# Moving the variance's subtraction from VectorE to GpSimd in an attention stage's layer norm

## The chip, the cores and the metric

The kernel runs on one core of one Trainium2 chip. Its engines are TensorE (PE in the profile, its weight loads PEld), VectorE (DVE), ScalarE (ACT), GpSimd (POOL) and SyncE (SP), which here issues the transfers. The metric is the device time of one execution in microseconds.

## The reference

The input is x of 4 images, 384 channels, 128 x 128 pixels, in float32. Two layers are computed. The first normalises x in groups of channels, then applies the channel attention below, and adds x. The second is a depthwise 7 x 7 convolution with weights that depend on the image. Only the first layer matters here, and of it the part down to the depthwise convolutions:

```python
mu = jnp.mean(x, axis=1, keepdims=True)
var = jnp.mean(jnp.square(x - mu), axis=1, keepdims=True)
x_norm = (x - mu) / jnp.sqrt(var + EPS_LN) * w[None, :, None, None] + b[None, :, None, None]
q = _dwconv3x3(_conv1x1(x_norm, wq), dwq)
k = _dwconv3x3(_conv1x1(x_norm, wk), dwk)
v = _dwconv3x3(_conv1x1(x_norm, wv), dwv)
```

The mean and the variance of a pixel run over its 384 channels. EPS_LN is 1e-5.

## The kernel before, in words

The kernel goes through three stages. A first stage computes, for each image, the layer norm, the 1 x 1 convolutions to q, k and v, their 3 x 3 depthwise convolutions, and the products of q with k. A second stage applies the attention to v. After all four images a last stage computes the second layer. In the profile the first stage of the first image lies at about 125 to 1240 us, and those of the others follow behind the second stages.

In the first stage an image is cut into 16 blocks (NB) of 8 rows, 1024 pixels. The 384 channels are three groups of 128 partitions, and q, k and v together nine chunks (M9) of 128 channels. Each block is worked on as follows; every engine has its own program, written out by hand, and semaphores tie them together. A Fori loop holds two blocks; the first and the last blocks of an image are written out.

- **Statistics, one block ahead.** ScalarE writes the group-normalised input and its square (`make_y`, line 724). TensorE sums both over the channels (`stats`, line 1013) into PSUM, as a tile of 128 x 128 in which a pixel's sums stand on several partitions. ScalarE's `copy_stats` copies the mean of the squares to `sqm` (line 731) and squares the mean into `mu2` (line 732). VectorE's `invert` computes `var = (sqm + EPS_LN) - mu2` (line 1331) and its reciprocal (line 1334). ScalarE takes the root (`root`, line 736), TensorE spreads it (`spread`, line 1022), ScalarE copies it to `rs` (line 741), and GpSimd multiplies the input with it (`normalise`, line 633), in two halves.
- **Tiles.** TensorE makes 18 tiles of 128 x 512 (`u_tile`, line 1031), two for each chunk, in two PSUM banks by turns. ScalarE evicts each to `ubuf` (`evict_u`, line 760); ahead of that it copies two rows of the block before (line 756).
- **Depthwise taps.** A chunk has a centre tap and eight others. VectorE computes seven chunks: ScalarE writes the centre tap to PSUM (`centre`, line 771), and VectorE adds the eight taps (`tap`, line 1355), four of a chunk by turns with four of the next. Two chunks' PSUM areas are used by turns, so that a centre waits until the chunk two ahead of it is done (`chunk_done`). GpSimd computes the other two chunks (`chunk`): centre and two taps by itself (lines 645 and 656), six products by ScalarE (`product`, line 782), and eight additions (line 662). The product for an addition is requested when an earlier addition has freed its buffer.
- **Turning.** TensorE transposes finished rows of q and k (line 1044), ScalarE copies them (line 808), and TensorE accumulates the products of q with k (line 1051). ScalarE also squares q and k (`square`, line 794).

The places in ScalarE's and TensorE's order are given by the tile number t. For each t, ScalarE evicts tile t first, then does what stands at t: centres at t = 5, 8, 10, 13 and 15 (the sixth and the seventh at t = 0 and 2 of the next block), `copy_stats` at t = 10, `root` at t = 12, copies to `rs` at t = 13 and 15. GpSimd's product for z = 6 (the seventh addition) stands at t = 10 too, behind `copy_stats`; that for z = 7 at t = 11. VectorE's `invert` for the next block stands in the third of its seven chunks, between two taps. The last block of an image prepares no next one, and the first block of an image is prepared ahead of the loop.

Of the kernel before, what the change touches and what calls it, by code (L numbers as in the profile page):

```python
# [9 lines left out]
ALU = mybir.AluOpType  # L10
ACT = mybir.ActivationFunctionType
# [3 lines left out]
B, C, H, W = 4, 384, 128, 128  # L15
# [4 lines left out]
HEAD = C // HEADS  # L20
EPS_GN = 1e-5
EPS_LN = 1e-5
EPS_NORM = 1e-12
EPS_NX = 1e-6

RB = 8
NB = H // RB
# [60 lines left out]
def build(nc, x, w_qkv, dw_qkv, chans, w_avg, w_max, w_mix_ch,  # L88
# [3 lines left out]
    with ctx:  # L92
        def sb(name, shape):
            return ctx.enter_context(nc.sbuf_tensor(name, shape, F32))

        def sem(name):
            return ctx.enter_context(nc.semaphore(name))
# [4 lines left out]
        ps = ctx.enter_context(nc.psum_tensor("ps", [P, 8, 512], F32))  # L102
# [7 lines left out]
        eps_gn = sb("eps_gn", [P, 1])  # L110
# [14 lines left out]
        mu2 = sb("mu2", [P, W])  # L125
        sqm = sb("sqm", [P, W])
        var = sb("var", [P, W])
# [116 lines left out]
        passed = sem("passed")  # L244
# [18 lines left out]
        stats_copied = sem("stats_copied")  # L263
        var_ready = sem("var_ready")
# [93 lines left out]
        def rows_of(i):  # L358
            return (1 if i == 0 else 0), RB
# [4 lines left out]
        def blocks(eng, b, head, body):  # L364
            for i in range(head):
                body(b * NB + i, i, i % 2, b * (NB // 2) + i // 2, i)
            with eng.Fori(0, (NB - 2 - head) // 2) as k:
                for odd in range(2):
                    body(b * NB + k * 2 + (head + odd), None, odd, b * (NB // 2) + k + head // 2, k * 2 + (head + odd))
            for i in (NB - 2, NB - 1):  # L370
                body(b * NB + i, i, i % 2, b * (NB // 2) + i // 2, i)
# [6 lines left out]
        def pool_count(n, c):  # L378
            return n * (len(POOL_CHUNKS) * POOL_OPS) + (POOL_OPS * (c + 1) + 2)
# [16 lines left out]
        def supergroups(eng, body, ahead=False):  # L396
            with eng.Fori(0, NSG // 2 - ahead) as k:
                for par in range(2):
                    body(k * 2 + par, par, k, False)
            if ahead:  # L400
                for par in range(2):
                    body(NSG - 2 + par, par, NSG // 2 - 1, par == 1)
# [5 lines left out]
        def images(eng, body):  # L408
            with eng.Fori(0, B - 1) as b:
                body(b, False)  # L410
            body(B - 1, True)
# [206 lines left out]
        @block.gpsimd  # L618
        def _(pool):
            nc.gpsimd.memset(ones[:], 1.0).then_inc(const_set, 1)  # L620
            nc.gpsimd.memset(mean_c[:], 1.0 / C).then_inc(const_set, 1)
            nc.gpsimd.memset(zrow[:], 0.0)
            nc.gpsimd.memset(zero1[:], 0.0).then_inc(const_set, 1)
            nc.gpsimd.memset(eps_gn[:], EPS_GN).then_inc(const_set, 1)

            nc.gpsimd.memset(ubuf, 0.0).then_inc(const_set, 1)
            pool.sem_inc(pool_step, 2)

            def normalise(n, odd, j):

                pool.wait_ge(rs_copied, n * 2 + (j + 1))
                px = xin[:, odd, :, TILE * j:TILE * (j + 1)]
                nc.gpsimd.tensor_tensor(px, px, rs[:, TILE * j:TILE * (j + 1)].unsqueeze(1).broadcast_to([P, G, TILE]),  # L633
                                        ALU.mult).then_inc(xn_ready, 1)

            def chunk(n, i, c, between={}):

                m = POOL_CHUNKS[c]
                r0, r1 = rows_of(i)
                acc = accv[:, m // 3, r0 * W:r1 * W].rearrange("p (r w) -> p r w", w=W)  # L640
                done = pool_count(n, c) - POOL_OPS
                pool.wait_ge(u_evicted, n * U_TILES + (HALVES * (ORDER.index(m) + 1) + 2))
                pool.wait_ge(v_stored[m // 3], n * 16 + 16)
                pool.sem_inc(passed, 1)
                nc.gpsimd.tensor_scalar(acc, ubuf[:, m, r0 + 1:r1 + 1, 1:W + 1], dw[:, m, 4:5], None, ALU.mult
                                        ).then_inc(pool_step, 1)
                step = 1
                for z in range(NT):
                    dy, dx = TAPS[z]
                    part = prod[:, 2 if z < POOL_OWN else z % 2, r0 * W:r1 * W].rearrange("p (r w) -> p r w", w=W)  # L650
                    if z < POOL_OWN:
                        if z > 0:

                            pool.wait_ge(pool_step, done + step)
                            pool.sem_inc(passed, 1)
                        nc.gpsimd.tensor_scalar(part, ubuf[:, m, r0 + dy:r1 + dy, dx:dx + W],  # L656
                                                dw[:, m, 3 * dy + dx:3 * dy + dx + 1], None, ALU.mult).then_inc(pool_step, 1)
                        step += 1
                    else:
                        pool.wait_ge(prod_ready, n * (2 * ACT_PRODS) + (c * ACT_PRODS + z - POOL_OWN + 1))  # L660
                    pool.wait_ge(pool_step, done + step)
                    nc.gpsimd.tensor_tensor(acc, acc, part, ALU.add).then_inc(pool_step, 1)  # L662
                    step += 1
                    if z in between:
                        between[z]()
                assert step == POOL_OPS

            def image(b, last_image):
                for j in range(HALVES):
                    normalise(b * NB, 0, j)  # L670

                def first(n, i, odd, half, idx):
                    chunk(n, i, 0)
                    chunk(n, i, 1, {} if i == NB - 1 else {0: lambda: normalise(n + 1, 1 - odd, 0),
                                                            1: lambda: normalise(n + 1, 1 - odd, 1)})

                blocks(pool, b, 2, first)

            images(pool, image)

            pool.wait_ge(batch_done, B)
            nc.gpsimd.memset(xw, 0.0).then_inc(pads_zero, 1)
            nc.gpsimd.memset(y, 0.0).then_inc(pads_zero, 1)

            def units(m, par, half, last):
                for k in range(UNITS):
                    s = (par * UNITS + k) % 2
                    n = CG * B * XP
                    flat = [t[:, s].rearrange("p a x -> p (a x)") for t in (y, s2, s4)]

                    pool.wait_ge(yw_ready, m * UNITS + (k + 1))
                    pool.sem_inc(passed, 1)
                    nc.gpsimd.tensor_tensor(flat[1][:, 0:n - 1], flat[0][:, 0:n - 1], flat[0][:, 1:n], ALU.add).then_inc(pair_ready, 1)  # L693
                    pool.wait_ge(pair_ready, m * UNITS + (k + 1))
                    pool.sem_inc(passed, 1)
                    nc.gpsimd.tensor_tensor(flat[2][:, 0:n - 3], flat[1][:, 0:n - 3], flat[1][:, 2:n - 1], ALU.add).then_inc(quad_ready, 1)  # L696

            supergroups(pool, units)
# [3 lines left out]
        def _(act):  # L702
            A = nc.scalar.activation
# [24 lines left out]

            def copy_stats(n):
                act.wait_ge(stat_ready, n + 1)  # L730
                A(sqm[:], ps[:, 6, W:2 * W], ACT.Copy)
                A(mu2[:], ps[:, 6, 0:W], ACT.Square, bias=zero1[:, 0:1]).then_inc(stats_copied, 1)

            def root(n):
# [78 lines left out]
            def image(b, last_image):  # L813
                act.wait_ge(cur_set, b + 1)
                make_y(b * NB, 0, b * (NB // 2))
                copy_stats(b * NB)
                root(b * NB)
                for j in range(HALVES):
# [451 lines left out]
        def _(dve):  # L1270
            V = nc.vector
# [55 lines left out]
            group_norm(1, gn_r[:], gn_nb[:], then)  # L1327

            def invert(n):
                dve.wait_ge(stats_copied, n + 1)  # L1330
                V.scalar_tensor_tensor(out=var[:], in0=sqm[:], scalar=EPS_LN, in1=mu2[:], op0=ALU.add, op1=ALU.subtract  # L1331
                                       ).then_inc(var_ready, 1)
                dve.wait_ge(var_ready, n + 1)
                V.reciprocal(rvar, var[:]).then_inc(rvar_ready, 1)

            def tap(n, i, odd, d, z, after):
# [22 lines left out]
            def image(b, last_image):  # L1359
# [42 lines left out]
                def thus(ins):  # L1402
                    step[0] += 1
                    ins.then_inc(small, 1)
                    dve.wait_ge(small, b * SMALL + step[0])
# [7 lines left out]
                dve.wait_ge(nroot_ready, b + 1)  # L1413
                thus(V.tensor_scalar(norm[:], norm[:], EPS_NORM, None, ALU.max))
                thus(V.reciprocal(rnorm[:], norm[:]))
# [248 lines left out]
```

## Time and profile before

| what | value |
|---|---|
| median of 3 runs | 8223.87 us (8220.47 to 8225.1) |
| the profiled execution's own time | 8229.14 us |
| its span in the profile | 8227.2 us |
| VectorE busy | 7103.3 us (86%) |
| TensorE busy, matmul | 6936.2 us (84%) |
| GpSimd busy | 4909.6 us (60%) |
| ScalarE busy | 4897.2 us (60%) |

The busy times are sums over the span of one profiled execution, all stages together, so an engine with 60% can be full in one stage and idle in another. A wait counts as idle, and so does the issuing of transfers. The profiled execution stands for the kernel: its time is within 0.1% of the median.

### The profile page before, as it was taken

The page shows a single profiled execution, that of the slowest core. Times are in us where ns is not written, and L with a number is a line of the kernel's source. Part 1 is how long each engine was busy: PE and PEld are TensorE (multiplying, and loading weights), DVE is VectorE, ACT ScalarE, POOL GpSimd, SP SyncE. Part 2 cuts the span into 40 slices and gives each one's busy share as a digit, 9 for nine tenths or more (in the row PEclk, how much of TensorE's full clock was granted, in tenths as well). Part 3 has the DMA queues.
Part 4 walks back from the last instruction along what each step waited for, and adds up shares of the span by engine and source line. Part 5 has one row for each costly group of instructions (what it writes and reads, how often), then busy time and mean ns, then how long its engine had stood idle before and what let it go on. Part 6 is the DMA issues. An engine that isn't in the chain of part 4 may idle for free.

```text
span 8227.2 us, 175082 instructions
## 1 busy us (share of the span) xinstructions
PE 6936.2 (84%) x61474; PEld 3754.7 (46%) x61474; DVE 7103.3 (86%) x6148; ACT 4897.2 (60%) x7937; POOL 4909.6 (60%) x1788
## 2 busy tenths in 40 slices
PE   4989897979989897998997979998988777777777
PEld 2555454445555444455554445555544443333433
DVE  5999997979999987999997979999968677677776
ACT  2777774457777743777775447777743444444433
POOL 3888881058888700888883038888800555555545
PEclk7999998989999998999998989999989888888888
DMA  4111105911111187111112931111056555555555
GB/s 164 46 39 46 44 39 171 301 68 47 42 43 46 43 266 227 42 46 46 39 46 96 311 127 44 47 44 40 37 167 207 136 144 148 140 144 148 142 144 136
DMA packets 658331, 874.35 MB, mean 106 GB/s; under 512 B 48944, under 2 KB 444208, under 8 KB 641328
## 3 DMA queue, kind: packets, MB, share of 16 engines
q1 hardware_dynamic: 602288, 839.73, 32.5%
q10 hardware_dynamic: 55296, 25.19, 1.2%
q8 instruction: 404, 6.62, 0.3%
q14 instruction: 343, 2.81, 0.1%
HBM read 562.74 MB, written 301.99 MB: 105 GB/s over the span
## 4 chain that ended last, share of the span: by engine, by line
issue 47%; DVE 20%; SPq 16%; PE 11%; ACT 2%; POOL 2%; DMA 1%; DVEq 1%; ACTq 0%; POOLq 0%
SPq L611 13%; DVE ps L1355 13%; PE ps L1031 4%; PE ps L1157 3%; SPq L586 3%; DVE arena L1355 2%; PE ps L1044 1%; PE ps L1051 1%; DVE arena L1474 1%; DVE var L1331 1%; DMA arena<-x_scratch 1%; DVE arena L1480 1%; ACT ps L771 1%; DVE arena L1487 1%; POOL arena L662 1%
## 5 line engine op out<-in xcount | busy, mean ns | idle before, releaser
L1355 DVE SCALAR_TENSOR_TENSOR ps<-arena,dw,ps 128x1024 f32<-128x1024 f32 (+1 forms) x3136 | 3803.0, 1275 | 208.3 <-ACT ps L771 191.6
L1031 PE MATMUL ps<-arena 128*128 128x512 f32 x6912 | 3179.5, 601 | 68.7 <-ACT arena L760 54.7
L662 POOL TENSOR_TENSOR arena<-arena 128x1024 f32<-128x1024 f32 (+1 forms) x1024 | 2405.4, 2349 | 633.8 <-ACT arena L782 576.9
L1031 PEld LDWEIGHTS ps<-arena 128*128 128x128 f32 x6912 | 1262.2, 193 | 1332.4 <-issue 1224.1
L1236 PE MATMUL ps<-arena 32*26 32x512 f32 x34560 | 1362.0, 672 | 445.4 <-DVE arena L1566 283.3
L951 ACT ACTIVATE arena<-arena 128x128 f32<-128x128 f32 x1920 | 753.0, 482 | 1027.6 <-DMA arena<-x_scratch 924.7
L633 POOL TENSOR_TENSOR arena<-arena 128x1536 f32<-128x1536 f32 x128 | 440.4, 3442 | 1390.9 <-ACT arena L741 1390.9
L1236 PEld LDWEIGHTS ps<-arena 32*26 32x26 f32 x34560 | 702.3, 103 | 1105.1 <-issue 900.7
L1157 PE MATMUL ps<-arena 128*128 128x512 f32 x2304 | 1052.3, 603 | 5.5 <-ACT arena L893 5.5
L760 ACT ACTIVATE arena<-ps,bias_u 128x512 f32<-128x512 f32 x1152 | 780.5, 678 | 358.3 <-PE ps L1031 357.9
L782 ACT ACTIVATE arena<-arena,dw 128x1024 f32<-128x1024 f32 (+1 forms) x768 | 872.4, 1136 | 158.4 <-POOL arena L662 158.1
L693 POOL TENSOR_TENSOR arena<-arena 128x2143 f32<-128x2143 f32 x120 | 468.6, 3905 | 821.2 <-ACT arena L951 821.2
L1044 PE MATMUL ps<-ident,arena 128*128 128x128 f32 x3048 | 484.0, 283 | 325.2 <-ACT arena L808 218.0
L771 ACT ACTIVATE ps<-arena,dw 128x1024 f32<-128x1024 f32 (+1 forms) x448 | 498.1, 1112 | 426.3 <-DVE arena L1355 426.3
L656 POOL TENSOR_SCALAR arena<-arena,dw 128x1024 f32<-128x1024 f32 (+1 forms) x256 | 722.8, 2823 | 14.0 <-POOL arena L662 14.0
L1044 PEld LDWEIGHTS ps<-ident,arena 128*128 128x128 f32 x3048 | 376.0, 144 | 749.2 <-issue 315.0
L1563 DVE TENSOR_TENSOR arena<-arena 128x2139 f32<-128x2139 f32 x120 | 358.1, 2984 | 333.6 <-POOL arena L696 333.6
L1157 PEld LDWEIGHTS ps<-arena 128*128 128x128 f32 x2304 | 422.8, 192 | 470.5 <-issue 469.1
L1355 DVE SCALAR_TENSOR_TENSOR arena<-arena,dw,ps 128x1024 f32<-128x1024 f32 (+1 forms) x448 | 567.4, 1266 | 0.4
L1051 PE MATMUL ps<-arena 128*128 128x144 f32 (+1 forms) x3072 | 540.4, 316 | 13.0 <-ACT arena L808 10.6
L696 POOL TENSOR_TENSOR arena<-arena 128x2141 f32<-128x2141 f32 x120 | 502.1, 4184 | 21.4 <-POOL arena L693 21.4
L1051 PEld LDWEIGHTS ps<-arena 128*128 128x128 f32 x3072 | 483.3, 203 | 47.1 <-ACT arena L808 30.0
(142 smaller groups left out, 6593.5 us busy)
## 6 DMA issues: line engine op xcount, KB each, us to landing
arena<-in_x SPq DMA_DIRECT2D x224, 768.0 KB, 5.7
arena<-in_x SPq DMA_DIRECT2D x64, 1536.0 KB, 6.3
arena<-v_scratch SPq DMA_DIRECT2D x128, 768.0 KB, 6.6
x_scratch<-arena SPq DMA_DIRECT2D x384, 256.0 KB, 3.3
v_scratch<-arena SPq DMA_DIRECT2D x180, 512.0 KB, 2.6
arena<-x_scratch SPq DMA_DIRECT2D x288, 256.0 KB
out<-arena SPq DMA_DIRECT2D x1152, 52.0 KB
arena<-in_toep SPq DMA_DIRECT2D x96, 364.0 KB, 6.4
```

What stands on the lines that cost most here:

```text
L611: sp.dma_start(dst, src).then_inc(og_stored[k], 16)
L656: nc.gpsimd.tensor_scalar(part, ubuf[:, m, r0 + dy:r1 + dy, dx:dx + W], dw[:, m, 3 * dy + dx:3 * dy + dx + 1], None, ALU.mult).then_inc(po ...
L662: nc.gpsimd.tensor_tensor(acc, acc, part, ALU.add).then_inc(pool_step, 1)
L760: A(ubuf[:, m, 2 + ROWS_T * j:2 + ROWS_T * (j + 1), 1:W + 1], ps[:, 4 + t % 2, :].rearrange("p (r w) -> p r w", w=W), ACT.Identity, bias=b ...
L782: A(prod[:, z % 2, r0 * W:r1 * W].rearrange("p (r w) -> p r w", w=W), ubuf[:, m, r0 + dy:r1 + dy, dx:dx + W], ACT.Copy, scale=dw[:, m, 3 * ...
L951: ins = A(y[:, s, B * c + b, PAD:PAD + W], xw[:, k, B * c + b, :], ACT.Identity, bias=bias, scale=scale)
L1031: ins = mm(ps[:, 4 + t % 2, :], wc[:, k, P * m:P * (m + 1)], xin[:, odd, k, TILE * j:TILE * (j + 1)], start=(k == 0), stop=(k == G - 1))
L1044: ins = pe.transpose(ps[:, 6, P * (x - xs[0]):P * (x - xs[0] + 1)], accs[:, odd, 2 * g + q, W * r:W * (r + 1)], ident[:])
L1051: ins = mm(ps[:, 7, WOFF[a]:WOFF[a] + hi - lo], qT[:, 0, P * a:P * (a + 1)], qT[:, 1, lo:hi], start=(start and a == 0), stop=stop, skip_gr ...
L1157: ins = mm(ps[:, s + a, :], at[:, k, P * a:P * (a + 1)], vin[:, j, k], start=(k == 0), stop=(k == G - 1))
L1236: ins = mm(ps[WIN_Y * c:WIN_Y * c + OUT_Y, bank + r, :].rearrange("p (b w) -> p b w", b=B), weights(r, c), moving(r, c), start=start, stop ...
L1355: V.scalar_tensor_tensor(out=dst if last else acc, in0=ubuf[:, m, r0 + dy:r1 + dy, dx:dx + W], scalar=dw[:, m, 3 * dy + dx:3 * dy + dx + 1 ...
```

## The change

GpSimd gets a function `variance` that waits for ScalarE's two copies and subtracts `mu2` from `sqm`; `var_ready` is now signalled there. It stands ahead of the loop for an image's first block, and for each further block between the sixth and the seventh of GpSimd's additions in its first chunk (`between`, z = 5). ScalarE's copy to `sqm` becomes an Identity with a bias of 1e-5 (the tile `eps_gn`), so that the epsilon is in `sqm` already. VectorE's `invert` keeps the reciprocal alone and waits for `var_ready`. An increment of the semaphore `passed`, on which nobody waits, stands beside both waits.

```diff
+assert EPS_LN == EPS_GN
...
+            def variance(n):
+
+                pool.wait_ge(stats_copied, n + 1)
+                pool.sem_inc(passed, 1)
+                nc.gpsimd.tensor_tensor(var[:], sqm[:], mu2[:], ALU.subtract).then_inc(var_ready, 1)
+
...
             def image(b, last_image):
+                variance(b * NB)
                 for j in range(HALVES):
                     normalise(b * NB, 0, j)
 
                 def first(n, i, odd, half, idx):
-                    chunk(n, i, 0)
+                    chunk(n, i, 0, {} if i == NB - 1 else {5: lambda: variance(n + 1)})
...
             def copy_stats(n):
                 act.wait_ge(stat_ready, n + 1)
-                A(sqm[:], ps[:, 6, W:2 * W], ACT.Copy)
+                A(sqm[:], ps[:, 6, W:2 * W], ACT.Identity, bias=eps_gn[:, 0:1])
                 A(mu2[:], ps[:, 6, 0:W], ACT.Square, bias=zero1[:, 0:1]).then_inc(stats_copied, 1)
...
             def invert(n):
-                dve.wait_ge(stats_copied, n + 1)
-                V.scalar_tensor_tensor(out=var[:], in0=sqm[:], scalar=EPS_LN, in1=mu2[:], op0=ALU.add, op1=ALU.subtract
-                                       ).then_inc(var_ready, 1)
                 dve.wait_ge(var_ready, n + 1)
+                dve.sem_inc(passed, 1)
                 V.reciprocal(rvar, var[:]).then_inc(rvar_ready, 1)
```

## Rows read from the trace of the kernel before

**Rows 1.** VectorE's waits, 240 to 1215 us: total us, times, longest us.
```profile
DVE ps L1355 <- ACT ps L771: 20.1, 10, 5.9
```

**Rows 2.** Groups by line and shape: count, busy us, mean ns, idle time before.
```profile
L662 POOL TENSOR_TENSOR arena<-arena 128x1024 f32<-128x1024 f32 x960 | 2271.5, 2366 | 586.1 <-ACT arena L782 533.3
...
L760 ACT ACTIVATE arena<-ps,bias_u 128x512 f32<-128x512 f32 x1152 | 780.5, 678 | 358.3 <-PE ps L1031 357.9
...
L662 POOL TENSOR_TENSOR arena<-arena 128x896 f32<-128x896 f32 x64 | 133.9, 2092 | 47.7 <-ACT arena L782 43.6
...
L741 ACT ACTIVATE arena<-ps 128x512 f32<-128x512 f32 x128 | 74.1, 579 | 16.0 <-PE ps L1022 16.0
L1331 DVE SCALAR_TENSOR_TENSOR var<-sqm,mu 128x128 f32<-128x128 f32 x64 | 66.2, 1035 | 50.2 <-ACT mu L732 50.2
```

**Rows 3.** Tile var, its first instruction: shortest, median and longest in ns.
```profile
L1331 DVE SCALAR_TENSOR_TENSOR var<-sqm,mu x64: 292/1131/2087, 132.1 to 5874.8; 128x128 f32<-128x128 f32 x64
```

**Rows 4.** Line 1331 by stretch: length, VectorE's busy us (instructions), granted clock, transfers.
```profile
125.00:200.00 75.00, 0.89 (x2) 0.90 0.07 27
200.00:260.00 60.00, 0.34 (x1) 0.94 0.06 25
...
330.00:400.00 70.00, 1.13 (x1) 1.00 0.12 46
```

**Rows 5.** VectorE's timeline, 820 to 980 us: start, length, instruction, [idle before].
```profile
885.33 1.14 DVE L1331 SCALAR_TENSOR_TENSOR var<-sqm,mu 128x128 f32<-128x128 f32 x1
886.50 0.95 DVE L1334 RECIPROCAL std<-var 128x128 f32<-128x128 f32 x1
...
888.49 1.27 DVE L1355 SCALAR_TENSOR_TENSOR arena<-arena,dw,ps 128x1024 f32<-128x1024 f32 x1
889.67 8.57 DVE L1355 SCALAR_TENSOR_TENSOR ps<-arena,dw,ps 128x1024 f32<-128x1024 f32 x7
...
912.14 6.06 DVE L1355 SCALAR_TENSOR_TENSOR ps<-arena,dw,ps 128x1024 f32<-128x1024 f32 x5 [0.53 <-ACT ps L771]
```

**Rows 6.** ScalarE's timeline, 820 to 980 us.
```profile
849.24 1.12 ACT L771 ACTIVATE ps<-arena,dw 128x1024 f32<-128x1024 f32 x1 [2.85 <-DVE arena L1355]
...
872.46 1.15 ACT L782 ACTIVATE arena<-arena,dw 128x1024 f32<-128x1024 f32 x1 [2.34 <-POOL arena L662]
...
879.37 0.36 ACT L732 ACTIVATE mu<-ps,zero 128x128 f32<-128x128 f32 x1
...
881.56 0.69 ACT L760 ACTIVATE arena<-ps,bias_u 128x512 f32<-128x512 f32 x1 [0.79 <-PE ps L1031]
...
887.49 0.40 ACT L736 ACTIVATE rstd<-std,zero 128x128 f32<-128x128 f32 x1 [0.90 <-DVE std L1334]
...
888.93 0.67 ACT L760 ACTIVATE arena<-ps,bias_u 128x512 f32<-128x512 f32 x1
889.79 1.12 ACT L771 ACTIVATE ps<-arena,dw 128x1024 f32<-128x1024 f32 x1 [0.19 <-DVE arena L1355]
```

**Rows 7.** GpSimd's timeline, 820 to 980 us.
```profile
851.58 4.82 POOL L662 TENSOR_TENSOR arena<-arena 128x1024 f32<-128x1024 f32 x2 [3.71 <-ACT arena L782]
...
867.63 12.16 POOL L662 TENSOR_TENSOR arena<-arena 128x1024 f32<-128x1024 f32 x5
880.93 2.36 POOL L662 TENSOR_TENSOR arena<-arena 128x1024 f32<-128x1024 f32 x1 [1.14 <-ACT arena L782]
883.95 2.36 POOL L662 TENSOR_TENSOR arena<-arena 128x1024 f32<-128x1024 f32 x1 [0.67 <-ACT arena L782]
```

**Rows 8.** TensorE's timeline, 841 to 902 us.
```profile
875.92 2.83 PE L1013 MATMUL ps<-arena,to_row 128*32 128x128 f32 x96 [1.70 <-ACT arena L808]
...
885.63 2.74 PE L1031 MATMUL ps<-arena 128*128 128x512 f32 x6
...
901.14 0.80 PE L1044 MATMUL ps<-ident,arena 128*128 128x128 f32 x4 [2.01 <-ACT arena L741]
```

**Rows 9.** Busy us by stretch, all engines (PE, PEld, DVE, ACT, POOL), granted clock.
```profile
901.00:904.00 3.00, 2.86 (x11) 2.54 (x12) 3.00 (x3) 2.69 (x6) 3.00 (x2) 0.59 0.00 0
```

## The prediction

> **What bounds the kernel now.** I read the page's engine table first, where VectorE is the busiest engine, but that is an average over three stages, and the change sits in the first alone. So next come the waits of VectorE in the middle of that stage, then the groups by line and shape, then one block (820 to 980 us) engine by engine in the timeline. In 975 us of the stage VectorE waits 20.1 us, ten times, and always for a centre that ScalarE writes [rows 1]: the sixth of a block, such as the 0.53 us ahead of 912.14 [rows 5]. Otherwise it goes through its taps without a gap. So what VectorE stops doing there is a gain, as far as the others can follow. That "as far" is the whole question, and the timelines of ScalarE, GpSimd and TensorE answer it.
>
> **What is removed.** The subtraction of line 1331 costs VectorE 66.2 us in 64 executions [rows 2]. For 128 elements its length is strange: 0.292 us at best, 1.131 us in the median [rows 3]. Two rows tell why. It starts at 885.33 and ends at 886.47, and the GpSimd addition that had begun at 883.95 ends at 886.31, just before it [rows 5, 7]: it waited for GpSimd's instruction to end. With the start of the reciprocal at 886.50 the place costs VectorE 886.50 - 885.33 = 1.17 us in a block. In the first block of an image it takes 0.89 less the 0.29 of the image's start, 0.60 us; in the second 0.34; from the third on 1.13 [rows 4]. With 0.03 us to the reciprocal these are 0.63, 0.37 and 1.16 to 1.17 us. An image has 15 such places in its 16 blocks (the last block prepares none): one of each of the first two kinds and 13 of the third, so 13 x 4 = 52 of the third in all. Taken whole that would be 66.2 - 4 x 0.29 = 65.0 us, and with 60 x 0.03 some 66.8 us.
>
> **What is added.** On GpSimd one subtraction of 128x128. No row has that size there. The nearest are additions of 1024 and 896 elements, 2.366 and 2.092 us [rows 2]: 0.274 us for 128 elements more. Down to 128 that gives 2.092 - 6 x 0.274 = 0.45 us, which I take; the bounds are 0.27 (the elements alone) and 2.09 (the shortest that the trace shows). Does it lie on a path? The squared mean is written at 879.37 + 0.36 = 879.73 [rows 6]; the five additions from 867.63 end at 879.79, and the next starts at 880.93 after 1.14 us of waiting for ScalarE's product [rows 7]. The new subtraction stands in exactly that gap: 0.45 us from some 879.9, done at about 880.4. The gap is no accident of this block. In ScalarE's program the product for the seventh addition stands behind the two copies, so GpSimd has to sit out that product of some 1.1 us anyway. At 2.09 us the seventh addition would come about 1 us late; the 0.67 us of waiting ahead of 883.95 [rows 7] takes up most of it. So on GpSimd I cost it at nothing in the 60 blocks, and without that cover at 0.45 us each.
>
> VectorE's wait moves from the copies to the subtraction. Behind it in VectorE's queue stand the reciprocal and all later taps. The variance is there at about 880.4, VectorE comes at 885.33: 4.9 us of margin, so nothing. The two semaphore increments ride beside running work.
>
> ScalarE's copy becomes an Identity with a bias. Between such forms rows 2 show 0.678 against 0.579 us at 512 elements, so 0 to 0.1 us, and I take 0.1. It moves the squared mean to 879.83; the next eviction waits 0.79 us for TensorE ahead of 881.56 [rows 6] and covers it. No group of the view by line puts a table load at the first stage's lines, where both functions already run.
>
> At the four image starts nothing covers it: the chain there is copy, subtraction, reciprocal, root, spread. 0.1 for the bias, 0.45 instead of 0.29 for the subtraction, and one more engine crossed, some 0.05 us, make 0.3 us each, 1.2 us in all (bounds: nothing, and 4 x 2.0 = 8 us).
>
> **A rule that speaks against it.** GpSimd's 0.45 us is worked out from rows 2 and VectorE's 0.292 us without a neighbour is in rows 3, a ratio of 1.5. The Trainium skill (GPSIMD Engine Reference, section 4.1, Engine selection) says to keep elementwise work on VectorE because GpSimd takes about twice as long with two inputs. By that ratio the subtraction would take an estimated 0.58 us, and the image starts would lose 0.5 us more in total, 8184.2 in place of 8183.7. The rule compares the engines alone; here VectorE pays 1.13 us beside a busy GpSimd.
>
> **How much of the 1.17 us gets through.** After the reciprocal VectorE finishes a chunk at 888.49 + 1.27 = 889.76, ScalarE writes the fourth centre from 889.79, and VectorE can begin the next chunk only behind that [rows 5, 6]. With the change the chunk is done at 888.59 and the centre could start at 888.62. Can ScalarE? Three things stand ahead of it: the root (which waited 0.90 us for the reciprocal ahead of 887.49, so that wait goes), a square, and the eviction of 888.93, which waits for the tile that TensorE makes from 885.63 [rows 6, 8]. That tile takes 2.74 us and is done at 888.37. So the eviction starts at 888.40 at the earliest, 0.53 us earlier than now, and the centre 0.67 us later, at 889.07: 0.72 us earlier than 889.79, not 1.17.
>
> Would that tile come earlier? I follow it back. TensorE runs without a gap from the statistics at 875.92, which waited 1.70 us for ScalarE [rows 8]. ScalarE had been held until 872.46 by a GpSimd addition, 2.34 us [rows 6]. GpSimd had run without a stop since 851.58, where it had waited 3.71 us for a product [rows 7], and that product stands behind the centre of 849.24, which had waited 2.85 us for VectorE [rows 6]. From 849.24 to the tile's end are 39.1 us in which the removed instruction does not occur. This leg keeps its length, and it becomes the path: VectorE, ScalarE, GpSimd, ScalarE, TensorE, ScalarE, VectorE. VectorE will wait about 0.45 us at the fourth centre. Behind the centre all follows VectorE again: the next centre now has room, and TensorE waits 2.01 us for ScalarE at 901.14 [rows 8], of which about 1.3 are left.
>
> **The sum.** 52 x 0.72 = 37.4 us; the first two blocks, whose gain is below 0.72, in full: 4 x (0.63 + 0.37) = 4.0; less 1.2 at the starts: 40.2 us. The profiled execution took 8229.14 us, of which the span is 8227.2; it becomes 8188.9. The median of the runs is 5.3 us below the profiled one, so there 8223.9 - 40.2 = 8183.7. From no change a measurement of this kernel can tell about 0.2%, 16.4 us.
>
> **The rivals.** *All of it comes through.* 66.8 - 1.2 = 65.6 us, 8158. For it: VectorE is the only engine without slack. Against: the leg of 39.1 us, whose every link shows a wait for the link before. It needs a tile 0.45 us earlier than the rows allow. Chance 0.17.
>
> *The short waits at the sixth centre go as well.* TensorE's granted clock is 0.59 in the 3 us from 901 [rows 9], after the idle 2.01 us, and the wait of 0.53 at 912.14 follows. With 1.3 us idle it may stay at full speed; before, it also stayed there behind equally long gaps, so I don't count on it. If half of the ten waits of rows 1 are of this kind, five in an image, that is 4 x 5 x 0.53 = 10.6 us more, 8173. Chance 0.13.
>
> *It does nothing, or a little.* Another of ScalarE's waits, or the seventh addition at 2 us and more, gives back most of it: gains of 0 to 16 us, 8208 to 8224 (chance 0.08), or 16 to 28 us (chance 0.08).
>
> *Slower: the clock falls in the tiles that now set the path.* TensorE's run from 875.92 starts behind 1.70 us of idling [rows 8], and today any lateness up to 0.5 us there is free. If the clock fell there as it does at 901, 3 us at 0.59 would hold the tile up by 3 x 0.41 = 1.2 us [rows 9], and each block would come out 1.2 - 0.72 = 0.5 us longer, some 30 us in all, 8254. It decides from falls in 6 of 10 blocks on. Against: the change does not lengthen the idling ahead of it. Chance 0.04.
>
> *VectorE waits for GpSimd's subtraction.* By the mechanism, GpSimd reaches its place late and the reciprocal and all taps behind it stand still. It needs GpSimd 4.9 us late in a block; each further us costs 60, so 6 us late gives 60 - 40 = 20 us more, 8244. Against: the 1.14 us gap in every block by the order of ScalarE's program. Chance 0.02. This is where the Trainium skill's rule on GpSimd's speed, cited above, would bite.
>
> **How the numbers follow.** The forecast, 8172 to 8196 (0.60 to 0.95 us a block), has 0.48, centre 8183.7. Faster by over 0.2% is 0.48 + 0.17 + 0.13 + 0.08 = 0.86; within 0.2% 0.08; slower 0.06. A range from 8153 to 8205 takes in the forecast, the waits that go and most of the full gain.
>
> **What the next profile would show.** Right: line 1331 gone; a GpSimd subtraction of about 0.45 us between the sixth and seventh addition, with the seventh no later; the reciprocal still 0.95 us; a new group of waits of VectorE for ScalarE's centre, 0.4 to 0.5 us each, just behind the reciprocal; ScalarE's eviction there waiting for TensorE instead of the root waiting for VectorE. Wrong: no such wait (then the full gain), a VectorE wait ahead of the reciprocal, or a lower granted clock in the statistics and the tiles behind them.

## The result

The kernel after takes 8137.2 us (median of 5 runs, 8131.0 to 8138.4) against 8223.9 (5 runs, 8217.6 to 8225.6): a ratio of 0.9895, interval 0.9881 to 0.9908, or 86.7 us less. The forecast was 8183.7 with a range from 8153 to 8205: right in its direction, but less than half of the gain, and the time lies below the range. The two rivals that would have given more came true together, and the waits that the second was about fell by twice its price.

The profiled execution's span is 8136.3 us against 8227.2. First the tile of the variance in the kernel after, its instructions (shortest, median and longest in ns) and who waited for it:

```profile
L641 POOL TENSOR_TENSOR var<-sqm,mu x64: 455/458/463, 132.2 to 5780.0; 128x128 f32<-128x128 f32 x64
...
who waited for it (us, times):
  DVE std L1340: 54.7, 4
```

GpSimd's subtraction takes 0.458 us (forecast 0.45), and VectorE waits for it only at the four image starts. Then GpSimd's timeline in one middle block, to be laid beside [rows 7]:

```profile
855.52 12.16 POOL L669 TENSOR_TENSOR arena<-arena 128x1024 f32<-128x1024 f32 x5
867.90 0.46 POOL L641 TENSOR_TENSOR var<-sqm,mu 128x128 f32<-128x128 f32 x1 [0.22 <-ACT mu L740]
868.91 2.37 POOL L669 TENSOR_TENSOR arena<-arena 128x1024 f32<-128x1024 f32 x1 [0.56 <-ACT arena L790]
871.85 2.37 POOL L669 TENSOR_TENSOR arena<-arena 128x1024 f32<-128x1024 f32 x1 [0.57 <-ACT arena L790]
```

The subtraction lies in the gap; the seventh addition still waits 0.56 us for its product. VectorE's timeline in the same block, beside [rows 5]:

```profile
829.78 6.06 DVE L1361 SCALAR_TENSOR_TENSOR ps<-arena,dw,ps 128x1024 f32<-128x1024 f32 x5 [3.60 <-ACT ps L779]
...
873.22 0.95 DVE L1340 RECIPROCAL std<-var 128x128 f32<-128x128 f32 x1
...
875.20 1.27 DVE L1361 SCALAR_TENSOR_TENSOR arena<-arena,dw,ps 128x1024 f32<-128x1024 f32 x1
876.38 8.57 DVE L1361 SCALAR_TENSOR_TENSOR ps<-arena,dw,ps 128x1024 f32<-128x1024 f32 x7
...
941.67 0.95 DVE L1340 RECIPROCAL std<-var 128x128 f32<-128x128 f32 x1
```

From reciprocal to reciprocal there are 941.67 - 873.22 = 68.45 us. Before, the reciprocals stood 70.25 us apart in blocks like the one shown, and about 69.62 us in those without the short wait at the sixth centre. One pair of each, the second from 886.50 [rows 5] on:

```profile
600.27 0.95 DVE L1334 RECIPROCAL std<-var 128x128 f32<-128x128 f32 x1
669.88 0.95 DVE L1334 RECIPROCAL std<-var 128x128 f32<-128x128 f32 x1
...
956.75 0.95 DVE L1334 RECIPROCAL std<-var 128x128 f32<-128x128 f32 x1
```

So the whole 1.17 us comes through (69.62 to 68.45), and where that wait stood another 0.63. No wait follows the reciprocal. ScalarE in this block, beside [rows 6]:

```profile
837.13 1.12 ACT L779 ACTIVATE ps<-arena,dw 128x1024 f32<-128x1024 f32 x1 [2.85 <-DVE arena L1361]
...
874.38 0.39 ACT L744 ACTIVATE rstd<-std,zero 128x128 f32<-128x128 f32 x1
...
876.30 0.69 ACT L768 ACTIVATE arena<-ps,bias_u 128x512 f32<-128x512 f32 x1 [0.40 <-PE ps L1039]
876.89 1.11 ACT L779 ACTIVATE ps<-arena,dw 128x1024 f32<-128x1024 f32 x1
```

Here the leg of the forecast, the chain of 39.1 us that was to set the path, is to be seen. The root no longer waits, the eviction waits 0.40 us for TensorE's tile, and the fourth centre starts 876.89 - 837.13 = 39.76 us after the centre at 837.13 from which that chain is counted (forecast 39.83, before 40.55). ScalarE really is late with that centre, by about 0.4 us. VectorE doesn't wait for it. TensorE's turn, beside [rows 8], waits 0.83 us and no longer 2.01, and the granted clock behind it, beside [rows 9], stays at full speed:

```profile
887.86 0.66 PE L1052 MATMUL ps<-ident,arena 128*128 128x128 f32 x4 [0.83 <-ACT arena L749]
```

```profile
887.00:890.00 3.00, 2.17 (x13) 1.69 (x13) 2.96 (x4) 2.98 (x6) 2.92 (x2) 1.00 0.00 0
890.00:894.00 4.00, 4.00 (x14) 2.01 (x13) 4.00 (x4) 2.49 (x5) 4.00 (x2) 1.00 0.16 38
```

VectorE's waits for centres from 240 to 1215 us, beside [rows 1], then over the whole span, after and before:

```profile
DVE ps L1361 <- ACT ps L779: 16.6, 5, 4.1
```

```profile
DVE ps L1361 <- ACT ps L779: 169.8, 26, 26.3
```

```profile
DVE ps L1355 <- ACT ps L771: 191.6, 48, 26.3
```

In the middle of the stage what is left are waits like the 3.60 us at 829.78, four in an image, and one of 1.6 us at 251 us. Most of the rest over the span are about 28 us at each image's start, which the change leaves as they were.

### The profile page after: what moved, and what is told of

Its sections match the earlier page's. It is cut to its first block, busy times and chain, and to the rows that moved or that the text cites. A ratio compares the mean times of both kernels' runs of the same rounds, so it can differ in the third digit from the quotient of the medians.

```text
span 8136.3 us, 175270 instructions
## 1 busy us (share of the span) xinstructions
PE 6893.9 (85%) x61474; PEld 3731.1 (46%) x61474; DVE 7036.4 (86%) x6084; ACT 4899.9 (60%) x7937; POOL 4936.8 (61%) x1852
## 4 chain that ended last, share of the span: by engine, by line
issue 40%; DVE 25%; SPq 18%; PE 12%; ACT 2%; POOL 1%; DVEq 1%; DMA 1%; ACTq 0%; POOLq 0%
SPq L612 14%; DVE ps L1361 13%; PE ps L1165 4%; PE ps L1039 3%; SPq L587 3%; DVE arena L1480 2%; DVE arena L1361 2%; DVE arena L1486 2%; DVE arena L1493 2%; DVE arena L1471 2%; PE ps L1052 1%; DVE rstd L1465 1%; PE ps L1059 1%; POOL arena L669 1%; SPq L576 1%
## 5 line engine op out<-in xcount | busy, mean ns | idle before, releaser
L1361 DVE SCALAR_TENSOR_TENSOR ps<-arena,dw,ps 128x1024 f32<-128x1024 f32 (+1 forms) x3136 | 3800.9, 1275 | 186.5 <-ACT ps L779 169.8
L1039 PEld LDWEIGHTS ps<-arena 128*128 128x128 f32 x6912 | 1251.2, 191 | 1337.5 <-issue 1214.1
L641 POOL TENSOR_TENSOR var<-sqm,mu 128x128 f32<-128x128 f32 x64 | 29.3, 459 | 1395.6 <-ACT mu L740 1395.6
L1165 PEld LDWEIGHTS ps<-arena 128*128 128x128 f32 x2304 | 421.8, 192 | 470.2 <-issue 468.7
L1059 PE MATMUL ps<-arena 128*128 128x144 f32 (+1 forms) x3072 | 522.1, 308 | 8.3 <-ACT arena L816 6.0
L732 ACT ACTIVATE arena<-arena,cur 128x1024 f32<-128x1024 f32 x384 | 470.7, 1231 | 35.2 <-DVE cur L1367 35.2
```

The source lines that it names most:

```text
L1039: ins = mm(ps[:, 4 + t % 2, :], wc[:, k, P * m:P * (m + 1)], xin[:, odd, k, TILE * j:TILE * (j + 1)], start=(k == 0), stop=(k == G - 1))
L1059: ins = mm(ps[:, 7, WOFF[a]:WOFF[a] + hi - lo], qT[:, 0, P * a:P * (a + 1)], qT[:, 1, lo:hi], start=(start and a == 0), stop=stop, skip_gr ...
L1165: ins = mm(ps[:, s + a, :], at[:, k, P * a:P * (a + 1)], vin[:, j, k], start=(k == 0), stop=(k == G - 1))
L1361: V.scalar_tensor_tensor(out=dst if last else acc, in0=ubuf[:, m, r0 + dy:r1 + dy, dx:dx + W], scalar=dw[:, m, 3 * dy + dx:3 * dy + dx + 1 ...
```

## The experiments

Each kernel was timed beside the kernel before on the same chip; the level of before moved between 8224 and 8238 us, so the table gives the ratio (with its interval) and the difference of the medians to its own before.

| kernel | median us | before | ratio, interval | difference |
|---|---|---|---|---|
| after | 8137.2 | 8223.9 | 0.9895, 0.9881 to 0.9908 | -86.7 |
| instruction put back, unused | 8212.3 | 8237.8 | 0.9967, 0.9955 to 0.9979 | -25.5 |
| before, subtraction earlier | 8170.2 | 8237.8 | 0.9920, 0.9904 to 0.9935 | -67.6 |
| before, TensorE's gap filled | 8219.8 | 8237.8 | 0.9978, 0.9969 to 0.9987 | -18.1 |
| after, fourth centre 0.49 us later | 8145.4 | 8237.8 | 0.9886, 0.9871 to 0.9901 | -92.4 |
| after, fourth centre 1.31 us later | 8186.0 | 8233.5 | 0.9943, 0.9926 to 0.9959 | -47.6 |
| after, 2 subtractions more | 8145.2 | 8233.5 | 0.9892, 0.9876 to 0.9909 | -88.4 |
| after, 8 subtractions more | 8159.4 | 8233.5 | 0.9912, 0.9896 to 0.9929 | -74.1 |
| after, a power on GpSimd | 9272.9 | 8233.5 | 1.1264, 1.1246 to 1.1283 | +1039.4 |
| after, plain copy kept | 8143.7 | 8236.1 | 0.9891, 0.9874 to 0.9907 | -92.4 |
| after, ScalarE's blocks written out | 8087.4 | 8236.1 | 0.9821, 0.9805 to 0.9838 | -148.6 |
| the same, TensorE's too | 8106.7 | 8236.1 | 0.9844, 0.9827 to 0.9860 | -129.3 |

**The instruction put back, with nobody waiting for it.**

```diff
 def invert(n):
+    dve.wait_ge(stats_copied, n + 1)
+    V.scalar_tensor_tensor(out=rstd2[:, 1], in0=sqm[:], scalar=EPS_LN, in1=mu2[:], op0=ALU.add, op1=ALU.subtract)
     dve.wait_ge(var_ready, n + 1)
```

> The kernel after, with the old instruction put back on VectorE in its old place, writing to a tile that nobody reads; the variance still comes from GpSimd. Theory (the instruction's whole length lies on VectorE's path, and with it come the short waits at the sixth centre): the instruction takes 1.0 to 1.15 us again, the blocks without a loop edge grow from 68.45 to 69.6 or 70.2 us, the waits at the sixth centre return, 8210 to 8230 us. Rival (what gained was that the variance is ready 5 us earlier and no longer hangs on VectorE): 8137 to 8165 us.

The instruction is as long as it was, and it ends just behind GpSimd's addition (883.68 + 2.37 = 886.05) again. Its group, one instance with the reciprocal behind it on VectorE, and that addition on GpSimd:

```profile
L1339 DVE SCALAR_TENSOR_TENSOR rstd<-sqm,mu 128x128 f32<-128x128 f32 x64 | 66.4, 1038 | 51.9 <-ACT mu L740 51.9
```

```profile
885.05 1.15 DVE L1339 SCALAR_TENSOR_TENSOR rstd<-sqm,mu 128x128 f32<-128x128 f32 x1
886.12 0.94 DVE L1342 RECIPROCAL std<-var 128x128 f32<-128x128 f32 x1
954.56 1.14 DVE L1339 SCALAR_TENSOR_TENSOR rstd<-sqm,mu 128x128 f32<-128x128 f32 x1
955.62 0.94 DVE L1342 RECIPROCAL std<-var 128x128 f32<-128x128 f32 x1
```

```profile
883.68 2.37 POOL L669 TENSOR_TENSOR arena<-arena 128x1024 f32<-128x1024 f32 x1 [0.57 <-ACT arena L790]
```

The block grows to 955.62 - 886.12 = 69.50 us, 1.05 more than after, 63 us in 60 blocks, and the time moves by some 61. So it is the instruction, not the variance's being ready earlier: the rival falls. One half of the expectation failed too: most of the short waits at the sixth centre stay away, 5 where before there were 21. That is part of why this kernel is 25 us below before with VectorE loaded nearly as before; the rest was not followed up. TensorE waits 1.89 us ahead of the turn here, instead of 2.01:

```profile
900.75 0.66 PE L1052 MATMUL ps<-ident,arena 128*128 128x128 f32 x4 [1.89 <-ACT arena L749]
```

**The subtraction on VectorE, but in GpSimd's gap.**

```diff
-if z == 2 and d == INVERT_IN and i != NB - 1:
+if z == 0 and d == INVERT_IN and i != NB - 1:
```

> The kernel before, with VectorE's subtraction and reciprocal two steps earlier in the same chunk, at about 880.6 in the block shown, where GpSimd waits (879.8 to 880.9). Theory (the length of the subtraction is the rest of the GpSimd instruction that it meets): it takes 0.3 to 0.45 us in the third and later blocks, 52 x 0.7 = 36 us less, 8188 us, or 8175 if the waits at the sixth centre go too. Rival (the length is the instruction's own, beside any busy GpSimd, or comes from its waits): it stays at 1.1 us and the time at 8216 to 8230.

All 64 executions now take about what the shortest took before [rows 3]. The tile's row, then GpSimd's timeline around one of them, which begins at 871.37 on VectorE, in the gap of 1.14 us:

```profile
L1331 DVE SCALAR_TENSOR_TENSOR var<-sqm,mu x64: 282/284/339, 133.2 to 5807.7; 128x128 f32<-128x128 f32 x64
```

```profile
858.45 12.16 POOL L662 TENSOR_TENSOR arena<-arena 128x1024 f32<-128x1024 f32 x5
871.74 2.36 POOL L662 TENSOR_TENSOR arena<-arena 128x1024 f32<-128x1024 f32 x1 [1.14 <-ACT arena L782]
```

1.13 - 0.28 = 0.85 us in a block is what the running GpSimd instruction cost, 52 x 0.85 = 44 us; the expectation had 0.7. The short waits are gone as well (15.8 us in four waits from 240 to 1215 us, all at the loop edge), and over the span the waits for centres fall by 20 us, so that 64 of the 67.6 us are accounted for. The mechanism is the theory's, but the gain is more than either of its two times (8188 and 8175, 36 and 49 us less than before). One digit in the old kernel would have brought three quarters of the change's gain. The Trainium skill (SBUF — State Buffer, section Who interferes with whom) says that a VectorE instruction with two SBUF inputs contends with a GpSimd instruction that reads SBUF, that the port pair which they share is an exclusive lock, and that the order of issue decides which of the two is blocked. The runs agree: 1.13 us with a GpSimd instruction already running, 0.28 without.

**TensorE's gap filled, in the kernel before.**

```diff
+if t == SPREAD_AT[1] + 1 and i not in (0, 1) and more:
+    for _ in range(7):
+        mm(ps[:, 7, WCOLS:512], ident[:], ident[:, 0:512 - WCOLS], start=False, stop=False, skip_group_check=True)
 if t in TURN_AT and i != 0:
```

> The kernel before, with seven small multiplications on TensorE into unused columns, in the gap of 2.0 us ahead of the turn at 901 (not in an image's first two blocks); VectorE, ScalarE and GpSimd are unchanged. Theory (the gap lets the granted clock fall, and the fall makes the wait of 0.5 to 0.6 us at the sixth centre): the clock behind the gap stays at 1.00, the blocks of 70.25 us become 69.62, some 10 to 14 us in all, 8210 to 8214 us. Rival (the clock falls for the idling of the whole block, or the wait has another cause): the waits stay, 8220 to 8230 us.

TensorE's timeline, the granted clock behind the gap (columns as in [rows 9]), and VectorE's reciprocals:

```profile
897.66 1.64 PE L1105 MATMUL ps<-ident 128*128 128x32 f32 x14
899.83 0.66 PE L1044 MATMUL ps<-ident,arena 128*128 128x128 f32 x4 [0.53 <-ACT arena L741]
```

```profile
899.00:902.00 3.00, 2.48 (x16) 1.89 (x16) 2.96 (x4) 2.98 (x6) 2.92 (x3) 1.00 0.00 0
902.00:905.00 3.00, 3.00 (x11) 1.53 (x10) 3.00 (x3) 1.49 (x4) 3.00 (x1) 1.00 0.00 0
```

```profile
885.19 0.95 DVE L1338 RECIPROCAL std<-var 128x128 f32<-128x128 f32 x1
954.83 0.95 DVE L1338 RECIPROCAL std<-var 128x128 f32<-128x128 f32 x1
```

The clock stays up, the short wait is gone from all blocks of this kind (69.64 us here, 70.25 before), and the kernel gains 18 us, although its subtractions add up to 70.3 us, 4 more than before. So the fall of the clock behind that gap did cause the wait. The median gains more than the expectation's 10 to 14 us, though the interval (11 to 26 us) reaches down to these. The short waits are gone but for three in second blocks, where the gap isn't filled, and the longer waits at ScalarE's loop edges shrink too, by 4.7 us in all.

**The fourth centre held up, in the kernel after.** The first kernel has one copy more on ScalarE ahead of the centre (the first of the added copies), the second all four.

```diff
+if t == CENTRE_AT[3]:
+    A(scores[:], hmask[:], ACT.Copy)
+    A(diag[:].rearrange("p g c -> p (g c)"), hmask[:, 0:384], ACT.Copy)
+    A(std2[:, 1], hmask[:, 0:W], ACT.Copy)
+    A(rstd2[:, 1], hmask[:, 0:W], ACT.Copy)
 if t in CENTRE_AT:
     centre(n, CENTRE_AT.index(t), i, odd)
```

> The kernel after, with one more copy of 480 elements on ScalarE just ahead of the fourth centre, some 0.45 us from start to start. Theory (VectorE needs the fourth centre only one tap later than the forecast had it, which leaves 0.8 us in the kernel after): no wait of VectorE, 8132 to 8145 us. Rival (the forecast's step: the centre is needed at once, and the lateness is merely not shown): 60 x 0.45 = 27 us more, 8160 to 8170 us, with waits at the fourth centre.

> The kernel after, with four more copies on ScalarE just ahead of the fourth centre (480, 384 and twice 128 elements), some 1.2 us from start to start. Theory (the centre has 0.8 us to spare in the kernel after, one tap more than the forecast had): VectorE waits some 0.4 us in a block, 15 to 30 us more than the kernel after, 55 to 75 us less than before. Rival (the forecast's step, no room): 1.2 us in a block, 72 us more than after, 10 to 20 us less than before.

ScalarE's timeline in the first kernel, then VectorE's:

```profile
875.02 0.59 ACT L835 ACTIVATE scores<-hmask 128x480 f32<-128x480 f32 x1
875.51 1.11 ACT L779 ACTIVATE ps<-arena,dw 128x1024 f32<-128x1024 f32 x1
```

```profile
874.50 8.57 DVE L1363 SCALAR_TENSOR_TENSOR ps<-arena,dw,ps 128x1024 f32<-128x1024 f32 x7
```

The centre starts 0.49 us later, and VectorE's seven taps run on without a gap, in 8.57 us as ever. In the second kernel the copies start at 883.88, the centre at 885.19, 1.31 us later, and now VectorE waits:

```profile
883.39 2.61 DVE L1366 SCALAR_TENSOR_TENSOR ps<-arena,dw,ps 128x1024 f32<-128x1024 f32 x2
886.33 6.06 DVE L1366 SCALAR_TENSOR_TENSOR ps<-arena,dw,ps 128x1024 f32<-128x1024 f32 x5 [0.33 <-ACT ps L779]
```

The wait stands behind two taps, not behind the chunk's end: the centre is wanted by the third tap of the group. So the kernel after has 1.31 - 0.33 = 1.0 us to spare there. The wait is as small as expected, 0.4 us in a block (68.87 us from reciprocal to reciprocal against 68.45), but the kernel loses some 40 us to after and not 15 to 30: the block's loss makes up 25, and the waits at ScalarE's loop edges grew by 10 us in all.

**More subtractions on GpSimd, in the kernel after.** Two and eight further ones right behind the variance's, to unused tiles; the two are shown, the other six go to scores and diag.

```diff
 nc.gpsimd.tensor_tensor(var[:], sqm[:], mu2[:], ALU.subtract).then_inc(var_ready, 1)
+nc.gpsimd.tensor_tensor(rstd2[:, 1], sqm[:], mu2[:], ALU.subtract)
+nc.gpsimd.tensor_tensor(std2[:, 1], sqm[:], mu2[:], ALU.subtract)
```

> The kernel after, with two further subtractions of 128x128 on GpSimd behind the one for the variance, to tiles that nobody reads, 0.92 us in a block. Theory (GpSimd's waits for ScalarE's products, 0.56 and 0.57 us right behind, cover them): as the kernel after, 80 to 92 us less than before. Rival (GpSimd is on the path): 60 x 0.92 = 55 us more than after, some 30 us less than before.

> The kernel after, with eight further subtractions on GpSimd, 3.7 us in a block. Theory: the waits right behind cover 1.1 us of it; the rest runs on through the second chunk and its two normalise steps, of which the second is then done about 1 us after TensorE's second tile of the next block could start; 20 to 60 us more than the kernel after. Rival (GpSimd always has the room, its later waits of 3.7 us take up all): as the kernel after.

Two more cost nothing that shows. Eight more keep GpSimd from 869.75 to 873.50, and a later wait of 1.69 us is still left:

```profile
873.50 4.80 POOL L677 TENSOR_TENSOR arena<-arena 128x1024 f32<-128x1024 f32 x2
...
909.78 2.38 POOL L677 TENSOR_TENSOR arena<-arena 128x1024 f32<-128x1024 f32 x1 [1.69 <-ACT arena L798]
```

They cost some 13 us, less than the 20 to 60 expected, and the middle blocks stay at 68.45 us. GpSimd's later waits hide nearly all of it.

**The reciprocal and the root as a power on GpSimd, in the kernel after.**

```diff
+pool.wait_ge(var_ready, n + 1)
+nc.gpsimd.tensor_tensor(rstd, var[:], minus_half[:, 0:1].broadcast_to([P, W]), ALU.pow).then_inc(rstd_ready, 1)
-V.reciprocal(rvar, var[:]).then_inc(rvar_ready, 1)
-A(rstd, rvar, ACT.Sqrt, bias=zero1[:, 0:1]).then_inc(rstd_ready, 1)
```

> The kernel after, with the reciprocal and the root replaced by one power of -0.5 on GpSimd (its second operand a constant), so that VectorE does nothing for the layer norm and ScalarE takes no root. No row shows how long a power takes. Theory (whatever VectorE leaves out in a block is gained, as long as GpSimd's waits of 1.1 us cover the new instruction): 0.86 x 60 = 52 us less than the kernel after, 135 to 145 us less than before, if the power takes 1.1 us or less. Rival (GpSimd becomes the bound, or TensorE now sets the block): the blocks stay above 68 us, less than 20 us gained, and a loss if the power takes more than about 4 us.

The power's row, in ns:

```profile
L645 POOL TENSOR_TENSOR rstd<-var,minus_half x64: 20745/20746/20755, 133.6 to 6894.9; 128x128 f32<-128x128 f32 x64
```

20.7 us for 128 elements a partition, 45 times the subtraction. That decides it, and the theory behind the run stays untested by it.

**The plain copy kept, and the loop edges.**

```diff
-A(sqm[:], ps[:, 6, W:2 * W], ACT.Identity, bias=eps_gn[:, 0:1])
+A(sqm[:], ps[:, 6, W:2 * W], ACT.Copy)
```

> The kernel after, with ScalarE's plain copy to sqm instead of the Identity with a bias; this leaves out the epsilon of 1e-5 in the layer norm's variance. Theory (0.09 us of ScalarE in a block are covered by its wait for TensorE): as the kernel after, within 4 us. Rival (the bias form holds up GpSimd's subtraction and with it something): 5 us or more less than the kernel after.

This kernel leaves out the layer norm's epsilon. Its time is that of after (0.9891 against 0.9895), and its middle blocks are 68.45 us long as well: the bias costs nothing that these runs could show. In the other two the waits that are left in the kernel after are taken on, with the first pair of lines in both kernels and the second pair in the second alone:

```diff
-blocks(act, b, 4, first)
+blocks(act, b, 12, first)
...
-blocks(pe, b, 4, first)
+blocks(pe, b, 12, first)
```

> The kernel after, with the first twelve blocks of an image written out in ScalarE's program instead of four, so that its loop runs once and not five times. In the kernel after VectorE's only waits in the middle of the stage are 3.5 to 4 us at ScalarE's loop edge, four in an image. Theory (they are ScalarE's restart at the loop edge): the four longer blocks of 72 us become 68.5, 4 x 4 x 3.6 = 58 us less than the kernel after, 140 to 150 us less than before, or somewhat less if the longer program brings waits of its own. Rival (another engine's loop edge holds the same place): less than 15 us gained.

> As the run beside it, with TensorE's first twelve blocks written out too. Theory (only ScalarE's loop edge matters): the same time as that run, within 8 us. Rival (TensorE's loop edge takes the place): 20 to 58 us less than that run.

With ScalarE's blocks written out VectorE has no wait from 240 to 1215 us, and over the whole span its waits for centres fall from the 169.8 us of the kernel after to 114.5 (group by line, VectorE's taps):

```profile
L1361 DVE SCALAR_TENSOR_TENSOR ps<-arena,dw,ps 128x1024 f32<-128x1024 f32 (+1 forms) x3136 | 3800.2, 1276 | 131.3 <-ACT ps L779 114.5
```

That kernel is the fastest of the study: 8087.4 us, 149 below before and 50 to 60 below after (the medians differ by 50, their distances to their own before by 62). Writing out TensorE's blocks as well leaves the first stages as they are (from the copy at line 1366 to the sum of the norms at line 1415, all four images: 4612.9 and 4615.0 us), so ScalarE's edge alone was the wait. That the second kernel is 19 us slower neither side expected; the time is lost behind the first stages, most of it in the last stage, and why was not followed up.

## Why the prediction was wrong

- **The length of the subtraction, and what ends it:** right. It was the GpSimd addition, and both the earlier place (0.28 us) and the instruction put back (1.15 us) show it. Only the second block's 0.34 us, read off the first image, was 2.09 and 1.08 us in the third and fourth; that is worth 0.7 us in the forecast's sum.
- **GpSimd's cost:** right, 0.458 us in a gap that has room for two more, and nearly for eight.
- **ScalarE's Identity:** right. It takes 0.35 us where the copy took 0.26, and nothing waits for it.
- **The image starts:** mis-sized. Forecast 0.3 us each, with some 0.05 for crossing to one more engine, which no run shows. In the first image the squared mean's start and the reciprocal's are 1.22 us apart after, as the rows show, and were 0.72 before (131.69 and 132.41):

```profile
131.61 0.36 ACT L740 ACTIVATE mu<-ps,zero 128x128 f32<-128x128 f32 x1
132.23 0.46 POOL L641 TENSOR_TENSOR var<-sqm,mu 128x128 f32<-128x128 f32 x1 [121.14 <-ACT mu L740]
132.83 0.95 DVE L1340 RECIPROCAL std<-var 128x128 f32<-128x128 f32 x1 [13.68 <-POOL var L641]
```

  GpSimd, idle for 121 us, starts 0.26 us behind the copy's end, and VectorE 0.14 behind the subtraction's. The other images have 1.22, 1.22 and 1.14 us. With the bias that is 0.6 us an image, 2.4 in all.
- **The leg of 39.1 us:** right in itself (39.76 us to the centre, 0.40 us of waiting for the tile).
- **"VectorE can begin the next chunk only behind that":** this is the step that failed. The seven taps that begin at 889.67 [rows 5] were read as the next chunk's. By the order that the kernel's text gives (four taps of a chunk by turns with four of the next, the older chunk's first), the first of them is the running chunk's fourth, the second its fifth, and only the third needs the new centre. It started at about 889.67 + 1.32 + 1.20 = 892.2, and the centre was written by 889.79 + 1.12 = 890.91: 1.3 us of room that the forecast didn't see. The lateness of 0.45 us fits into it, and the run with 1.31 us more shows where it ends. So 1.17 us came through and not 0.72: 66.8 us and not 41.4. The rows at hand could have told: the seven taps begin at 889.67, before the centre itself at 889.79 [rows 5, 6], and the wait ahead of 912.14 stands behind two taps that begin as soon as a chunk ends:

```profile
909.00 2.61 DVE L1355 SCALAR_TENSOR_TENSOR ps<-arena,dw,ps 128x1024 f32<-128x1024 f32 x2
```

- **The short waits at the sixth centre:** the rival named the mechanism and the filled gap shows it. Its price of 10.6 us is that of the short waits themselves, 21 in the four images and 11.2 us together, and none is left after. What it lacked are the waits of the same centre at ScalarE's loop edges. Before, the granted clock fell behind 27 of the 53 gaps ahead of TensorE's turn (0.51 to 0.71 on average over 3 us; behind the others it stayed at 1.00); 21 of the falls are followed by a short wait, and the other six by a loop edge, where VectorE then waits 4.5 to 5.9 us instead of 2.6 to 3.6. The stretch behind one such gap and the wait that follows:

```profile
539.00:542.00 3.00, 2.70 (x11) 2.51 (x12) 3.00 (x3) 2.85 (x6) 3.00 (x2) 0.62 0.00 0
```

```profile
555.68 4.87 DVE L1355 SCALAR_TENSOR_TENSOR ps<-arena,dw,ps 128x1024 f32<-128x1024 f32 x4 [5.90 <-ACT ps L771]
```

  After, the clock falls behind none of these gaps, and the waits at the edges are 54.8 us in all where they were 64.6. All waits for centres fell by 191.6 - 169.8 = 21.8 us. And the rival was priced beside the full gain where both had to be expected together: the shorter gap follows from VectorE's being earlier, whatever the fourth centre does.

The sum as the runs give it: 66.8 + 21.8 - 2.4 = 86.2 us. Its terms come from the two profiled executions, whose first stages are 88.8 us shorter in all; the medians differ by 86.7. That the sum meets the medians within a microsecond is in part luck, since the spans of the profiled executions differ by 90.9.

What stays open: with the instruction put back, TensorE's gap is only 0.12 us shorter than before, and yet the clock falls there 6 times and not 27. What decides between the two no run here shows.

## What to carry to other kernels

A wait counts at the instruction that needs the data. Before a late producer is charged to the consumer, the consumer's own instructions between the release and the first use have to be laid out from the program's order, here the two taps ahead of the first use, which decided between 0.72 and 1.17 us. A short VectorE instruction that takes four times its best length beside GpSimd is a matter of place: moving it within its own engine to a moment when GpSimd waits gave 67.6 us, moving it away 86.7. And an engine made faster shortens the idle gaps of others; where the granted clock falls behind such a gap today, that fall belongs in the sum.

## What the runs showed of the hardware that was not expected

A power on GpSimd takes 20.7 us on 128x128, where a subtraction takes 0.458. In about every second block of the kernel before, TensorE's granted clock fell behind an idle gap of 2.01 us, in the block shown to 0.59 on average over 3 us, most of it at the lower of its two levels (1.2 and 2.4 GHz); filling that gap with 14 small instructions kept it at the upper level. And a loop edge of ScalarE costs VectorE about 3.4 us in the kernel after (54.8 us at 16 edges), in spite of ScalarE's being busy only 60% of the span.
